# A fused Mamba scan on eight cores: finding, normalising and turning the second unit's token tiles at other places of the start

## The chip, the cores and the metric

The kernel runs as one program on all 8 cores of one Trainium2 chip. Every core has its own five engines: TensorE (PE in the profile), VectorE (DVE), ScalarE (ACT), GpSimd (POOL) and SyncE (SP), which only issues transfers. The metric is the device time of one execution in microseconds, set by the slowest core; lower is better.

## The reference, cut to what matters

```python
x1 = einsum('ij,bcj->bci', spiral_eye, x).transpose(0, 2, 1)   # a permutation of the 4096 tokens
x2 = flip(x1, axis=1)
def mamba(u, in_proj, conv_w, conv_b, x_proj, dt_w, dt_b, A_log, D, out_proj):
    x, z = split(u @ in_proj, 2)                    # 512 channels each
    x = silu(conv_b + sum(shifted(x, k) * conv_w[:, k] for k in range(4)))
    dt, Bs, Cs = split(x @ x_proj, [16, 32])
    delta = softplus(dt @ dt_w + dt_b)
    h = h * exp(delta[t] * A) + (delta[t] * x[t]) * Bs[t]   # for each token t: 512 channels x 16 states
    y[t] = sum_s(h * Cs[t]) + x[t] * D
    return (y * silu(z)) @ out_proj
m1 = mamba(layernorm(x1), ...); m2 = mamba(layernorm(x2), ...)
out = conv_w @ concat(despiral_eye @ m1, despiral_r_eye @ m2) + conv_b
```

There are 2 images of 256 channels and 4096 tokens; four cores share an image. Every core does the whole scan of both directions for its image and a quarter of the output tokens. `spiral_eye` is given as a dense 4096 x 4096 matrix of zeros and a single one in each row.

## The kernel before, in words

**Finding the tokens.** The permutation matrix is not multiplied out. For each of 32 tiles of 128 tokens, TensorE multiplies the tile's rows of `spiral_eye` (2 MB, loaded in 4 pieces of 512 KB each) with two columns that hold the places of the ones. This is the product `("f", i)`: 32 small bf16 matmuls (L728). ScalarE turns its result into row numbers in five small instructions (L898 to L906), GpSimd gathers the 128 token rows with an indirect transfer (`gather_x`, L1240), VectorE takes mean and variance (`moments`, L1321 and L1325), ScalarE normalises the tile in five instructions (`normalise`, L985 to L993), and TensorE turns it by 128 x 128 transposes (the product `("n", i)`, L734), which ScalarE takes into `x_in` (two instructions, L915).

**Units.** The scan runs over 16 units (8 chunks of 512 tokens in each of 2 directions). A unit needs four turned tiles (unit 0: tiles 0 to 3, unit 1: tiles 4 to 7). Ahead of its scan stand the products `x0` to `x3` (input projection, L776), `c0` to `c3` (the convolution as four diagonal matmuls, L786; ScalarE takes each at L930), the silu (`silu_x`, L1026, with a table load ahead of it and one behind it), `proj` (L792; taken at L942 and written to DRAM, from where the rows of B and C are loaded back as broadcasts, `load_b` L663 and `load_c` L672), and `d0` to `d3` (step sizes, L797; softplus in ScalarE L952, L1036, L1039; the end in VectorE, `step_sizes` L1314). GpSimd multiplies step sizes and x (`times_step`, L1208).

**Steps.** A unit has 16 steps; step g is counted over all units. A step has 4 blocks of 128 x 512. GpSimd makes the inputs of all 4 blocks (`bu`, L1270), ScalarE makes the decays (L1133), VectorE scans (L1335) and multiplies most blocks with C (L1341), GpSimd multiplies the rest (L1199), and TensorE sums over the states (`sum_block`, L810, three steps later). The ring of blocks is 5 deep. ScalarE may write the decays of a step's block only when VectorE is through with that block of the step before. Steps 1, 6 and 11 of a unit are those in which VectorE has one multiplication less.

**The order.** `Plan` writes the order of the products out by hand, and TensorE and ScalarE both follow it. All these products use two PSUM banks in turn, so a product waits until the one two places ahead of it has been taken. `plan.first` is the start, before step 0. After that `STEPS` says in which step of unit n the products of unit n + 1 stand; in a step TensorE makes two ahead of the sums and the others between them (`MAKE`), and ScalarE takes one in block 2 and the others in block 3 (`GRAB`). Before the change the start holds the search of all tiles 0 to 7, and tiles 4 to 7 of unit 1 are normalised, turned and taken there, between the products of unit 0. The last of GpSimd's gathers (`gather_x(7)`) and a wait for `("f", 7)` stand ahead of its first `bu`:

```python
            for i in range(EARLY_TILES - 1):
                gather_x(i)
            times_step(0, 0)
            gather_x(EARLY_TILES - 1)

            pool.wait_ge(made, took("f", EARLY_TILES - 1))
```

## Time and profile before

| what | value |
|---|---|
| median of 3 runs | 1908.65 us (1905.81 to 1909.76) |
| the profiled execution | 1905.59 us |
| its span on the slowest core (core 7) | 1903.8 us; the other cores 1895.6 to 1903.5 us |
| POOL, DVE, ACT, PE busy on core 7 | 91%, 89%, 76%, 73% of the span |
| mean busy share of the DMA queues of the spiral pieces and the B and C rows (q1) | 75.9% of 16 engines |

Times in the rows are microseconds from the start of the span of the core. A step of the scan takes some 6.8 us, a unit some 109 us, and the first scan instruction on core 7 begins at 125.21 us. The end behind the last scan takes under 40 us.

### The profile page before, as it was taken

The page shows a single profiled execution, that of the slowest core. Times are in us where ns is not written, and L with a number is a line of the kernel's source. Part 1 is how long each engine was busy: PE and PEld are TensorE (multiplying, and loading weights), DVE is VectorE, ACT ScalarE, POOL GpSimd, SP SyncE. Part 2 cuts the span into 40 slices and gives each one's busy share as a digit, 9 for nine tenths or more (in the row PEclk, how much of TensorE's full clock was granted, in tenths as well). Part 3 has the DMA queues.
Part 4 walks back from the last instruction along what each step waited for, and adds up shares of the span by engine and source line. Part 5 has one row for each costly group of instructions (what it writes and reads, how often), then busy time and mean ns, then how long its engine had stood idle before and what let it go on. Part 6 is the DMA issues. An engine that isn't in the chain of part 4 may idle for free.

```text
span 1903.8 us, 25032 instructions; the slowest of 8 cores (1895.6 to 1903.8 us)
## 1 busy us (share of the span) xinstructions
PE 1390.6 (73%) x7554; PEld 970.1 (51%) x7554; DVE 1703.1 (89%) x1891; ACT 1452.0 (76%) x3194; POOL 1733.7 (91%) x671
## 2 busy tenths in 40 slices
PE   1667786878868685775879776787879787776565
PEld 1224555555655564444556554555556555545444
DVE  0049999999999999989999999999999999999994
ACT  3367788777877878787887888788887888787763
POOL 0059999999999999999999999999999999999994
PEclk9868896866769697786768888877778777888798
DMA  8858888788888878878878879888888878887542
GB/s 257 288 159 267 248 265 262 224 274 267 245 255 249 268 241 255 252 237 254 250 259 241 258 245 279 255 245 255 251 252 253 258 245 258 264 252 217 179 166 83
DMA packets 149888, 463.22 MB, mean 243 GB/s; under 512 B 19920, under 2 KB 41680, under 8 KB 149744
## 3 DMA queue, kind: packets, MB, share of 16 engines
q1 hardware_dynamic: 141072, 444.59, 75.9%
q0 software_dynamic: 5120, 10.52, 1.9%
q10 hardware_dynamic: 3552, 6.42, 1.0%
q8 instruction: 62, 1.02, 0.2%
q14 instruction: 82, 0.67, 0.1%
HBM read 434.20 MB, written 27.26 MB: 242 GB/s over the span
## 4 chain that ended last, share of the span: by engine, by line
DVE 25%; issue 21%; PE 19%; POOL 13%; ACT 11%; DMA 8%; SPq 1%; DVEq 0%; ACTq 0%; POOLq 0%
DVE da_ps L1335 13%; POOL arena L1270 8%; PE g_ps L786 8%; DVE arena L1341 8%; DMA arena<-bc_scr 6%; PE y_ps L810 4%; POOL arena L1199 3%; ACT da_ps L1133 3%; DVE arena L1335 3%; PE g_ps L776 3%; DVE arena L1314 2%; PE g_ps L797 1%; PE y_ps L824 1%; DMA arena<-spiral_dram 1%; SPq L588 1%
## 5 line engine op out<-in xcount | busy, mean ns | idle before, releaser
L1270 POOL TENSOR_TENSOR arena<-arena 128x2048 f32<-128x2048 f32 x256 | 1159.4, 4529 | 13.4 <-PE y_ps L810 5.4
L1335 DVE TENSOR_TENSOR_SCAN da_ps<-da_ps,arena 128x512 f32<-128x512 f32 x708 | 879.2, 1273 | 59.9 <-ACT da_ps L1133 52.9
L1133 ACT ACTIVATE da_ps<-arena 128x512 f32<-128x512 f32 x1024 | 684.3, 684 | 17.5 <-ACT arena L915 0.5
L810 PEld LDWEIGHTS y_ps<-arena 128*128 128x128 f32 x4096 | 581.4, 167 | 137.0 <-issue 75.5
L810 PE MATMUL y_ps<-arena 128*128 128x128 f32 x4096 | 619.9, 319 | 31.4 <-POOL arena L1199 29.0
L1341 DVE TENSOR_TENSOR arena<-da_ps,arena 128x512 f32<-128x512 f32 x708 | 454.1, 671 | 1.3 <-DMA arena<-bc_scr 1.3
L1199 POOL TENSOR_TENSOR arena<-arena 128x512 f32<-128x512 f32 (+1 forms) x256 | 391.2, 1528 | 10.6 <-ACT arena L1000 6.1
L1335 DVE TENSOR_TENSOR_SCAN arena<-da_ps,arena 128x512 f32<-128x512 f32 x316 | 393.2, 1260 | 0.0
L786 PE MATMUL g_ps<-arena 128*128 128x512 f32 x512 | 256.6, 649 | 6.2 <-ACT arena L925 4.8
L1000 ACT ACTIVATE arena<-da_ps 128x2 f32<-128x2 f32 (+1 forms) x452 | 75.4, 167 | 195.3 <-DVE arena L1341 191.4
L977 ACT ACTIVATE arena<-arena 128x1024 f32<-128x1024 f32 x192 | 200.6, 1045 | 0.2 <-issue 0.2
L797 PE MATMUL g_ps<-arena 16*128 16x512 f32 x128 | 103.6, 944 | 87.8 <-ACT arena L942 79.7
L786 PEld LDWEIGHTS g_ps<-arena 128*128 128x128 f32 x512 | 100.2, 206 | 115.0 <-issue 105.6
L776 PE MATMUL g_ps<-arena 128*128 128x512 f32 x256 | 136.7, 685 | 25.8 <-ACT arena L925 21.5
L728 PE MATMUL g_ps<-arena 128*128 128x2 bf16 x1536 | 48.7, 164 | 132.3 <-issue 99.0
L1240 POOL DMA_INDIRECT arena<-x_tok_dram,rows x32 | 31.6, 987 | 104.1 <-ACT arena L906 100.5
L728 PEld LDWEIGHTS g_ps<-arena 128*128 128x128 bf16 x1536 | 46.7, 101 | 145.1 <-issue 125.5
L824 PE MATMUL y_ps<-arena 128*128 128x128 f32 x512 | 84.4, 329 | 48.2 <-ACT arena L1021 47.9
L824 PEld LDWEIGHTS y_ps<-arena 128*128 128x128 f32 x512 | 78.7, 238 | 58.6 <-issue 54.4
L1007 ACT ACTIVATE arena<-arena 128x1 f32<-128x1 f32 (+1 forms) x256 | 49.2, 192 | 72.8 <-DVE arena L1335 72.7
L776 PEld LDWEIGHTS g_ps<-arena 128*128 128x128 f32 x256 | 54.3, 224 | 88.2 <-issue 60.6
L792 PE MATMUL g_ps<-arena 128*48 128x512 f32 x128 | 82.0, 801 | 22.1 <-issue 22.1
(97 smaller groups left out, 1051.5 us busy)
## 6 DMA issues: line engine op xcount, KB each, us to landing
arena<-bc_scr SPq DMA_DIRECT2D x512, 512.0 KB, 6.6
arena<-spiral_dram SPq DMA_DIRECT2D x216, 512.0 KB, 9.2
arena<-despiral_dram SPq DMA_DIRECT2D x64, 512.0 KB, 7.4
y_scr<-arena SPq DMA_DIRECT2D x32, 512.0 KB, 9.6
xt_scr<-arena ACTq DMA_DIRECT2D x8, 512.0 KB, 8.6
xn_scr<-arena SPq DMA_DIRECT2D x32, 128.0 KB, 9.8
arena<-xt_scr SPq DMA_DIRECT2D x8, 512.0 KB, 9.2
arena<-in_proj_dram SPq DMA_DIRECT2D x2, 512.0 KB, 16.0
```

The lines of the kernel that those rows point to most:

```text
L728: m = nc.tensor.matmul(bank[:, 0:2], high, lay.places_bf[:, b], start=(b == 0), stop=(b == NT - 1))
L776: m = nc.tensor.matmul(bank, lay.w_in[:, k, col:col + P], moving, start=(k == 0), stop=(k == KD - 1))
L786: m = nc.tensor.matmul(bank, lay.conv_diag[:, j, a], x_pre[:, j, a:a + T], start=(a == 0), stop=(a == TAPS - 1))
L797: m = nc.tensor.matmul(bank, lay.w_dt[W:W + DTR, j * P:(j + 1) * P], proj[W:W + DTR], start=True, stop=True)
L810: m = nc.tensor.matmul(sums_at(q, b % KH), hb[g % RING][:, b, q * P:(q + 1) * P], ident, is_transpose=True, start=False, stop=last, skip_g ...
L824: m = nc.tensor.matmul(sums_at(q, k), xs[n % 2][:, at, q * P:(q + 1) * P], lay.skip_diag[n // NCH][:, at], start=(k == 0 and q % 2 == 0), ...
L977: nc.scalar.activation(piece, piece, ACT.Exp, scale=-3e38, accum_out=lay.zeros[:, p.cell:p.cell + 1]).then_inc(counted, 1)
L1133: nc.scalar.activation(da_ps[:, b], delta(n, k), ACT.Exp, scale=a_neg[n // NCH][:, k, st:st + 1]).then_inc(da_ready, 1)
L1199: nc.gpsimd.tensor_tensor(h, h, c_bc[g % C_RING][:, T:].unsqueeze(1).to_broadcast([P, BLOCKS - first, T]), ALU.mult).then_inc(hc_pool, 1)
L1270: nc.gpsimd.tensor_tensor(hb[g % RING].rearrange("p (s k) t -> p s k t", s=2), both, rows_b, ALU.mult).then_inc(bu_ready, 1)
L1335: nc.vector.tensor_tensor_scan(h, da_ps[:, b], hb[g % RING][:, b], where[:, st, k:k + 1], ALU.mult, ALU.add).then_inc(scanned, 1)
L1341: nc.vector.tensor_tensor(hb[g % RING][:, b], da_ps[:, b], c_bc[g % C_RING][:, b // 2 * T:(b // 2 + 1) * T], ALU.mult).then_inc(hc_vector, 1)
```

## The change

Tiles 5, 6 and 7 are searched (`("f", 5)` to `("f", 7)`) among the products of unit 0, ahead of `c3`, where `("f", 4)` moves ahead of `x2`. ScalarE normalises tiles 4 and 5 between the silu and the taking of `proj`, tile 6 after the taking of `proj`, and tile 7 between the two pairs of softplus. The four transposes of tiles 4 to 7 leave the start: they are made and taken in steps 0 and 1 of unit 0. The products of unit 1 therefore stand later in unit 0: `x0` to `x3` in steps 2 and 3 (before 0 and 1), `c0` in step 4, `c1` and `c2` in step 5, `c3` in step 6 (before one in each of steps 2 to 5), and the silu after step 6 (before after step 5); `proj` stays in step 7. GpSimd makes all eight gathers ahead of `times_step(0, 0)`, and VectorE all eight `moments` ahead of its first `step_sizes`. All other units are left as they are.

```diff
--- before.py
+++ after.py
@@ -46,12 +46,16 @@
 EARLY_RING = EYE_RING + 8
 C_LAG = 3
 SILU_AFTER = 5
+FIRST_SILU_AFTER = 6
 FLAG_UNIT = UNITS - 1
 
 
 
 STEPS = {0: [("x0", 1), ("x1", 1)], 1: [("x2", 1), ("x3", 1)], 2: [("c0", 1)], 3: [("c1", 1)], 4: [("c2", 1)], 5: [("c3", 1)],
          7: [("proj", 1)], 8: [("d0", 1), ("d1", 1)], 13: [("d2", 1), ("d3", 1)]}
+
+FIRST_STEPS = {0: [("n", 4), ("n", 5)], 1: [("n", 6), ("n", 7)], 2: [("x0", 1), ("x1", 1)], 3: [("x2", 1), ("x3", 1)], 4: [("c0", 1)],
+               5: [("c1", 1), ("c2", 1)], 6: [("c3", 1)], 7: [("proj", 1)], 8: [("d0", 1), ("d1", 1)], 13: [("d2", 1), ("d3", 1)]}
 MAKE = (2, 0, 9, 0)
 
 GRAB = (0, 0, 1, 9)
@@ -190,10 +194,9 @@
         self.again = again
         first = (block_products("x", 0) + block_products("c", 0) + [("proj", 0)] + block_products("d", 0))
         if not again:
-            first = ([("f", 0), ("f", 1), ("f", 2), ("n", 0), ("f", 3), ("n", 1), ("n", 2), ("n", 3)]
-                     + block_products("x", 0) + [("f", 4), ("c0", 0), ("c1", 0), ("f", 5), ("c2", 0), ("c3", 0), ("n", 4),
-                                                 ("proj", 0), ("n", 5), ("f", 6)] + block_products("d", 0)
-                     + [("f", 7), ("n", 6), ("n", 7)])
+            first = ([("f", 0), ("f", 1), ("f", 2), ("n", 0), ("f", 3), ("n", 1), ("n", 2), ("n", 3), ("x0", 0), ("x1", 0),
+                      ("f", 4), ("x2", 0), ("x3", 0), ("f", 5), ("c0", 0), ("f", 6), ("c1", 0), ("c2", 0), ("f", 7), ("c3", 0),
+                      ("proj", 0)] + block_products("d", 0))
         self.first = first
         self.products = first + [p for n in range(UNITS) for s in range(STEPS_PER_UNIT) for p in self.step(n, s)]
         self.index = {p: i for i, p in enumerate(self.products)}
@@ -203,7 +206,10 @@
         mine = []
         if not self.again:
             mine += [("f", i) for i, at in FIND_AT.items() if at == g and s in (7, 15)]
-        mine += [(kind, n + later) for kind, later in STEPS.get(s, []) if 0 <= n + later < UNITS]
+        if n == 0 and not self.again:
+            mine += FIRST_STEPS.get(s, [])
+        else:
+            mine += [(kind, n + later) for kind, later in STEPS.get(s, []) if 0 <= n + later < UNITS]
         if not self.again:
             mine += [("f", i) for i, at in FIND_AT.items() if at == g and s not in (7, 15)]
             mine += [("n", i) for i, at in TURN_AT.items() if at == g]
@@ -1079,25 +1085,19 @@
                 normalise(i)
                 take("n", i)
                 after("n", i)
-            for p in block_products("x", 0) + [("f", 4), ("c0", 0), ("c1", 0), ("f", 5), ("c2", 0), ("c3", 0)]:
+            for p in plan.first[plan.first.index(("x0", 0)):plan.first.index(("proj", 0))]:
                 take(*p)
             silu_x(0)
             nc.scalar.preload_act_table_set("natural_log_exp_and_others")
+
             normalise(4)
-            take("n", 4)
+            normalise(5)
             take("proj", 0)
             after("proj", 0)
-            normalise(5)
-            take("n", 5)
-            take("f", 6)
+            normalise(6)
             softplus_pair(0, 0)
+            normalise(7)
             softplus_pair(0, 2)
-            take("f", 7)
-            normalise(6)
-            take("n", 6)
-            normalise(7)
-            take("n", 7)
-            after("n", 7)
             act.wait_ge(a_ready, DIRS)
         else:
             act.wait_ge(cleared, 1)
@@ -1158,7 +1158,7 @@
                     if b == 1 and not again and g in COUNT_AT:
                         count(COUNT_AT[g])
                 assert not todo
-                if s == SILU_AFTER and (front or not again):
+                if s == (SILU_AFTER if n or again else FIRST_SILU_AFTER) and (front or not again):
                     if front:
                         silu_x(n + 1)
                     if not again and n >= NCH:
@@ -1247,10 +1247,9 @@
                                     element_offset=i * P * L).then_inc(value_got, 16)
 
         if not again:
-            for i in range(EARLY_TILES - 1):
+            for i in range(EARLY_TILES):
                 gather_x(i)
             times_step(0, 0)
-            gather_x(EARLY_TILES - 1)
 
             pool.wait_ge(made, took("f", EARLY_TILES - 1))
         else:
@@ -1356,16 +1355,10 @@
                 for k in range(KI):
                     m = nc.vector.tensor_scalar(lay.skip_diag[d][:, k], ident, d_skip[d][:, k:k + 1], None, ALU.mult)
             m.then_inc(cleared, 1)
-            for i in range(EARLY_TILES - 2):
+            for i in range(EARLY_TILES):
                 moments(i)
-        for j in (0, 1):
+        for j in range(KI):
             step_sizes(0, j, index["d" + str(j), 0])
-        if not again:
-            moments(EARLY_TILES - 2)
-        for j in (2, 3):
-            step_sizes(0, j, index["d" + str(j), 0])
-        if not again:
-            moments(EARLY_TILES - 1)
         for n in range(UNITS):
             front = n + 1 < UNITS
             for s in range(STEPS_PER_UNIT):
```

## Rows read from the trace of the kernel before

**Rows 1.** The page: its head and the busy times of core 7.

```profile
span 1903.8 us, 25032 instructions; the slowest of 8 cores (1895.6 to 1903.8 us)
...
PE 1390.6 (73%) x7554; PEld 970.1 (51%) x7554; DVE 1703.1 (89%) x1891; ACT 1452.0 (76%) x3194; POOL 1733.7 (91%) x671
```

**Rows 2.** Waits of POOL, 116 to 900 us: total, times, longest us.

```profile
POOL arena L1240 <- ACT arena L906: 6.8, 1, 6.8
POOL arena L1270 <- PE y_ps L810: 5.4, 6, 1.3
```

**Rows 3.** Waits of DVE, 125 to 900 us: total, times, longest us.

```profile
DVE da_ps L1335 <- ACT da_ps L1133: 28.0, 18, 4.5
```

**Rows 4.** Timeline of ACT on core 7: start us, duration us, instruction, idle before.

```profile
82.21 1.91 ACT L1026 ACTIVATE arena<-arena 128x2048 f32<-128x2048 f32 x1
...
86.39 0.60 ACT L993 ACTIVATE arena<-arena 128x256 f32<-128x256 f32 x1
...
94.11 0.59 ACT L942 ACTIVATE arena<-g_ps 48x512 f32<-48x512 f32 x1 [5.46 <-PE g_ps L792]
...
158.16 0.67 ACT L930 ACTIVATE arena<-g_ps,arena 128x512 f32<-128x512 f32 x1
...
162.20 1.91 ACT L1026 ACTIVATE arena<-arena 128x2048 f32<-128x2048 f32 x1
```

**Rows 5.** Timeline of PE on core 7.

```profile
72.00 0.94 PE L728 MATMUL g_ps<-arena 128*128 128x2 bf16 x32
...
87.72 6.35 PE L792 MATMUL g_ps<-arena 128*48 128x512 f32 x8
...
98.36 3.78 PE L797 MATMUL g_ps<-arena 16*128 16x512 f32 x4
...
134.39 7.14 PE L786 MATMUL g_ps<-arena 128*128 128x512 f32 x16
...
143.15 1.91 PE L810 MATMUL y_ps<-arena 128*128 128x128 f32 x16
...
164.21 5.30 PE L792 MATMUL g_ps<-arena 128*48 128x512 f32 x8 [3.95 <-issue]
```

**Rows 6.** Timeline of POOL on core 7.

```profile
106.20 2.34 POOL L1208 TENSOR_TENSOR arena<-arena 128x1024 f32<-128x1024 f32 x1 [5.25 <-DVE arena L1314]
...
116.33 8.97 POOL L1270 TENSOR_TENSOR arena<-arena 128x2048 f32<-128x2048 f32 x2
...
145.10 4.54 POOL L1270 TENSOR_TENSOR arena<-arena 128x2048 f32<-128x2048 f32 x1
```

**Rows 7.** Timeline of DVE on core 7.

```profile
111.78 1.41 DVE L1314 SCALAR_TENSOR_TENSOR arena<-g_ps,arena 128x512 f32<-128x512 f32 x2 [5.18 <-ACT arena L1039]
...
125.21 2.47 DVE L1335 TENSOR_TENSOR_SCAN da_ps<-da_ps,arena 128x512 f32<-128x512 f32 x2 [4.51 <-ACT da_ps L1133]
...
150.61 2.45 DVE L1335 TENSOR_TENSOR_SCAN da_ps<-da_ps,arena 128x512 f32<-128x512 f32 x2
...
166.42 2.46 DVE L1335 TENSOR_TENSOR_SCAN da_ps<-da_ps,arena 128x512 f32<-128x512 f32 x2 [2.19 <-ACT da_ps L1133]
```

**Rows 8.** Stretches, core 7: length, busy of PE, PEld, DVE, ACT, POOL; PEclk, DMA, GB/s.

```profile
98.00:124.00 26.00, 10.13 (x55) 4.05 (x52) 3.95 (x8) 14.53 (x37) 11.94 (x5) 0.50 0.25 75
...
128.00:160.00 32.00, 30.18 (x216) 19.03 (x215) 31.97 (x36) 23.19 (x58) 31.57 (x12) 1.00 0.84 255
```

**Rows 9.** Line L588, 40 to 60 us: the last twelve spiral pieces of the start.

```profile
L588 SPq DMA_DIRECT2D arena<-spiral_dram x12: 428/615/834, 42.9 to 50.2; - x12
...
DMA to landing us min/median/max: 7.3/15.1/19.0
```

**Rows 10.** Line L663, 90 to 130 us: the first four loads of B rows.

```profile
DMA to landing us min/median/max: 4.0/5.9/8.9
```

**Rows 11.** Timeline of POOL on core 3: its first inputs.

```profile
110.38 8.97 POOL L1270 TENSOR_TENSOR arena<-arena 128x2048 f32<-128x2048 f32 x2
```

**Rows 12.** Timeline of DVE on core 3: its last scan.

```profile
1855.66 1.27 DVE L1335 TENSOR_TENSOR_SCAN arena<-da_ps,arena 128x512 f32<-128x512 f32 x1
```

**Rows 13.** Timeline of DVE on core 7: its last scan.

```profile
1865.63 1.25 DVE L1335 TENSOR_TENSOR_SCAN arena<-da_ps,arena 128x512 f32<-128x512 f32 x1
```

## The prediction

> **What bounds the kernel now.** I read the page first: POOL and DVE are busy for 91% and 89% of core 7's span, ACT and PE for 76% and 73% [rows 1]. So the scan is shared by two engines that are both nearly full, and I looked at the waits of each. From its first `bu` to 900 us POOL is idle for some 5.4 us because of PE's sums and little else [rows 2], DVE for 28.0 us because of ACT's decays [rows 3]. Neither has room, so time can come from two places: the stretch before the scan starts, or less work of these two in the steps. The change takes nothing from POOL or DVE in the steps. What is left is the start: DVE scans first at 125.21 [rows 7], and POOL begins its first `bu` at 116.33 [rows 6]; until then they stand nearly idle.
>
> Does an earlier start reach the end? Two cores of this one execution answer. Core 3 begins `bu` at 110.38 and its last scan at 1855.66 [rows 11, 12]; core 7 begins at 116.33 and 1865.63 [rows 6, 13]. 5.95 us at the start are 9.97 us at the end, in the same direction: a start that comes sooner is not given back.
>
> The timelines of the start then show the chain. The silu ends at 82.21 + 1.91 = 84.12 [rows 4]; `proj` starts in PE only at 87.72 and takes 6.35 [rows 5]; `d0` starts at 98.36, 4.29 us behind `proj` [rows 5]; `times_step` runs in POOL at 106.20 to 108.54, and `bu` starts only at 116.33 [rows 6]. In each of these gaps stands work of unit 1: normalising and turning tile 4, then tile 5 and the search of tile 6, and at last the search of tile 7, for which POOL waits 6.8 us [rows 2] before the last gather.
>
> **The change, part by part (core 7).**
>
> *Searches moved ahead of the silu.* Two more searches (tiles 6 and 7) stand before `c3`; one takes 0.94 in PE [rows 5]. PE is never idle there, so the silu ends 1.9 later, at 86.0. Tile 7 is searched at about 77. Its pieces are the last of twelve issued from 42.9 to 50.2, and the longest took 19.0 to land [rows 9]: 69.2 at the latest, so no wait. The five small instructions of each search fit in ACT under the 3.5 us that a c product takes in PE (7.14 for two) [rows 5].
>
> *`proj` directly behind the silu.* In unit 0 `proj` started 0.10 after the silu (164.21 against 162.20 + 1.91) [rows 4, 5]. So it starts at 86.1 instead of 87.72. Its length is not settled: 6.35 here, 5.30 in unit 0 behind 3.95 idle [rows 5]. In the changed start PE idles from 81.8 to 86.1, 4.3 us, which is nearer to the second; I take 5.30 and keep 6.35 and 3.6 (eight matmuls of the rate of c: 7.14 / 16 each) as the ends. It ends at 91.4, 2.7 earlier than 94.07. Normalising tiles 4 and 5 hides under it: one takes 1.57 (tile 4: 85.42 to 86.99, the last of it in [rows 4]), the table is back at 87.3, both are done at 90.5.
>
> *`d0` behind `proj`.* The taking of `proj` costs 0.63 behind its end (94.07 to 94.70) [rows 4], and PE needs 0.1 more: `d0` at 92.1, against 98.36: 6.2 us gained. Tile 6 is normalised (1.57) behind the issue of the B and C rows (0.33), until 94.0, while PE makes `d0` (1.9) [rows 5]: nothing on the path. If that cover went, it would cost up to 1.6. Tile 7 needs 1.57 in the 2.49 us for which ACT waited for `d2`.
>
> *No search and no gather between `times_step` and `bu`.* `times_step` keeps its distance to `d0` (106.20 - 98.36 = 7.84), so it runs at 99.9 to 102.3, and `bu` follows at once: 102.3 instead of 116.33, **14.0 us earlier**. The B rows: issued at 96.39 before and now 2.7 earlier, they land 8.9 later at worst and 5.9 in the median [rows 10], so 102.6 at worst; bounds 0 to 0.3. The other gathers now run ahead of it, in idle time of POOL.
>
> *The first scan.* `step_sizes` of the second pair ended at 113.19 [rows 7], now at 107.0; the first `bu` is done at 106.8. The first scan begins at 107.0, 18.2 earlier, as tiles 6 and 7 no longer hold ACT before its first decays. But POOL moved by 14.0 only. It needs 33.3 us from the start of `bu` 0 to the end of `bu` 4 (116.33 to 149.64) [rows 6], all work but one wait for B rows. So `bu` 4 is ready at 135.6 and DVE, alone at 107.0 + 25.4 = 132.4 [rows 7], waits 3.2. Step 4 starts at 135.6 instead of 150.61: **15.0 us earlier**. What goes first behind the removed wait is thus POOL. From there on both run without a pause, and POOL's two waits for PE in steps 17 and 18 (1.03 and 1.31) take up the 1.0 by which POOL is the later.
>
> *What comes into steps 0 and 1.* Eight takings by ACT (0.4 each) and eight transposes. ACT is busy for 23.19 of 32 us in these steps [rows 8]; it loses here the takings of `x0` to `x3`, which are no shorter. Zero. If ACT were late at once, each us would be one for DVE.
>
> *Products of unit 1 later.* Step 5 now has two c products: PE has 7.1 + 1.9 for the sums of a step [rows 5], 9.0 in a step of 6.5. `c1` can start when ACT has taken `c0`, in step 4 at 137.2; `c2`, the sums and `c3` follow until 137.2 + 10.7 + 1.9 = 149.8. ACT wants `c3` 0.5 us into the step (158.16 before, in step 5) [rows 4]: at 149.7 now. So there is no slack left in PE here, but no wait of more than about 0.2.
>
> *The silu a step later.* It held up DVE for 2.19 before step 6 [rows 7]; now before step 7. The normalising of tile 8 is no longer just ahead of it (-1.57), but the step before it is the shorter kind (+0.6): 1.2 instead of 2.2. `proj` then runs 154.2 to 159.5 and the sums of step 4 until 161.4, while POOL wants them for `bu` 9 at 163.1. ACT reaches `proj` at 159.9. The step had slack of a whole step before, now it has 0.4 to 1.7. I count the gained 1.0 against small waits there: zero, from -1.0 to +3.
>
> **The sum.** 15.0 us. The profiled execution took 1905.6, 1.8 beyond its span, and would take 1890.6; it stands 3.0 below the median, so I go by the median: 1908.65 - 15.0 = **1893.7 us**.
>
> **Rivals.**
>
> *The moved products come late.* PE has no slack at `c3` and ACT little at `proj`; one us late in either is one us of DVE. With one c product (3.6) late, or `proj` at 6.35 in both places and the sums behind it at half pace (1.0 + 1.9, and 1 us of ACT), the gain is some 11: 1898. For it: 9.0 us of PE in a step of 6.5. Against: PE starts ahead of the step.
>
> *Slower: PE at its lower clock through steps 3 to 6.* The granted clock was 0.50 (1.2 GHz) in 98 to 124, where PE was busy for 10.13 of 26 us, and 1.00 (2.4 GHz) in 128 to 160 with 30.18 of 32 us busy [rows 8]. The change thins PE's work in steps 0 and 1. If the low clock stayed on, x products of 3.4, c products of 7.1, sums and skips of 3.9 would bring `c3` at about 173.5, 23.8 late: 1908.65 - 15.0 + 23.8 = 1917.5. It decides from 15 us of lateness, about four c products. Against it: PE is as busy from step 2 on as it was in 128 to 160, and all of those c products ran at the high clock.
> The Trainium skill says the same against this change ("TensorE: Matmul & The Clock Gate", Part 1: The HAM clock gate): the throttled state is the default, and only activity releases it, so a change that spreads PE's work thin must expect the low clock. The trace agrees for 98 to 124; no row shows steps 2 to 6 with the new order.
>
> *The gain is larger.* `proj` and `d0`, `d1` at the high clock would save up to 1.7 + 1.9 more: 1890.
>
> *No change.* The start is earlier, but something with a pace of its own (the spiral pieces, PE's sums) sets the later units and gives it back: 1908.7. Cores 3 and 7 speak against it [rows 11 to 13], and so do POOL's 5.4 us for PE in 780 us [rows 2].
>
> **How the numbers follow.** Forecast 0.58; late products 0.17; larger gain 0.12; no change 0.07; slower 0.06. About 0.2% (3.8 us) is what a measurement of this kernel tells from no change. Faster 0.58 + 0.17 + 0.12 = 0.87, same 0.07, slower 0.06. The range leaves out the last two and a bit of both neighbours: 1889 to 1901. The forecast's own range, from the ends of `proj` (+1.05, -1.7) and of steps 5 to 8 (+3, -1), is 1891 to 1898.
>
> **What would show it.** `proj` within 0.2 of the silu, at about 86; `bu` at 102 with no gather behind `times_step`; the first scan at 107 and step 4 at 136; one wait of DVE for POOL of some 3 us in steps 2 to 4; DVE's stall for the silu before step 7; no wait of PE for spiral pieces ahead of `c3`. I am wrong if the spiral pieces of tile 7 hold up `c3`, if the c products of steps 5 and 6 show the low clock or make ACT wait, or if the last scan moves by less than step 4 does.

## The result, and the profile after

The changed kernel takes **1894.87 us** (median of six runs, 1892.44 to 1899.92) against 1907.17 us for the kernel before on the same chip (six runs, 1904.52 to 1909.76): the medians are 12.3 us apart. The ratio is 0.994, 95% interval 0.9922 to 0.9958, which is 8 to 15 us. The forecast was 1893.7 us out of a gain of 15.0. The time lies inside the range and only 1.2 us off, and part of that is luck: the gain was taken 2.7 us too large, and the kernel before came out 1.5 us below the 1908.65 from which the forecast starts. A run in which one die took over 1% longer than the other at a lower granted clock is left out of all medians here.

The head of the page of the changed kernel, with its busy times (us, share of the span, instructions), and its costliest group on POOL:

```profile
span 1896.8 us, 25032 instructions; the slowest of 8 cores (1879.4 to 1896.8 us)
PE 1341.7 (71%) x7554; PEld 928.7 (49%) x7554; DVE 1705.3 (90%) x1891; ACT 1451.8 (77%) x3194; POOL 1734.1 (91%) x671
...
L1269 POOL TENSOR_TENSOR arena<-arena 128x2048 f32<-128x2048 f32 x256 | 1159.6, 4530 | 24.9 <-issue 22.3
```

POOL and DVE are as full as before [rows 1]; nothing in the steps became cheaper. The spans of the cores spread over 17.4 us here. The page shows core 5, but the forecast spoke of core 7, so I read core 7's start first.

PE of core 7 (start, duration, line, operation, tiles, count, idle time before it and what ended it), where [rows 5] are lines of the kernel before:

```profile
77.35 0.94 PE L734 MATMUL g_ps<-arena 128*128 128x2 bf16 x32
...
86.14 5.30 PE L798 MATMUL g_ps<-arena 128*48 128x512 f32 x8 [4.15 <-issue]
92.22 1.95 PE L803 MATMUL g_ps<-arena 16*128 16x512 f32 x4 [0.77 <-ACT arena L948]
```

`proj` starts at 86.14 in place of 87.72 and lasts 5.30 in place of 6.35; `d0` starts at 92.22 in place of 98.36. ACT of core 7, where [rows 4] stood:

```profile
84.13 1.91 ACT L1032 ACTIVATE arena<-arena 128x2048 f32<-128x2048 f32 x1
...
91.48 0.59 ACT L948 ACTIVATE arena<-g_ps 48x512 f32<-48x512 f32 x1 [1.14 <-PE g_ps L798]
```

POOL of core 7 [rows 6]: `times_step`, then `bu` 0 at once, with no gather between them.

```profile
98.52 2.34 POOL L1208 TENSOR_TENSOR arena<-arena 128x1024 f32<-128x1024 f32 x1 [17.58 <-DVE arena L1313]
101.26 9.00 POOL L1269 TENSOR_TENSOR arena<-arena 128x2048 f32<-128x2048 f32 x2 [0.40 <-DMA arena<-bc_scr]
```

DVE of core 7 [rows 7]: the second pair of step sizes, the first scan, the scans that open steps 4 and 7, and the last scan.

```profile
104.10 1.41 DVE L1313 SCALAR_TENSOR_TENSOR arena<-g_ps,arena 128x512 f32<-128x512 f32 x2 [5.73 <-ACT arena L1045]
105.81 2.47 DVE L1334 TENSOR_TENSOR_SCAN da_ps<-da_ps,arena 128x512 f32<-128x512 f32 x2 [0.30 <-POOL arena L1269]
...
132.50 2.47 DVE L1334 TENSOR_TENSOR_SCAN da_ps<-da_ps,arena 128x512 f32<-128x512 f32 x2 [1.21 <-POOL arena L1269]
...
153.89 2.47 DVE L1334 TENSOR_TENSOR_SCAN da_ps<-da_ps,arena 128x512 f32<-128x512 f32 x2 [1.84 <-ACT da_ps L1133]
...
1842.93 1.25 DVE L1334 TENSOR_TENSOR_SCAN arena<-da_ps,arena 128x512 f32<-128x512 f32 x1
```

So `bu` 0 came 15.07 earlier on this core, step 4 came 18.1 earlier, and the last scan 22.7 [rows 13]. Core 3's last scan came only 3.4 earlier (1852.26 against 1855.66 [rows 12]). One core is no measure of 12 us at the end. For everything that follows I therefore read the same instructions in the timelines of all eight cores, took each behind the first product of unit 0 on its own core, and averaged over the cores (us):

| kernel | bu 0 | first scan | step 4 | step 9 | step 16 | step 32 | step 255 | POOL idle ahead of bu 1–8 / 9–16 |
|---|---|---|---|---|---|---|---|---|
| before | 60.0 | 67.5 | 92.9 | 128.5 | 179.5 | 292.0 | 1802.8 | 2.4 / 0.5 |
| changed | 46.1 | 50.7 | 77.5 | 114.8 | 166.8 | 280.4 | 1790.4 | 3.9 / 1.3 |
| changed minus before | −13.9 | −16.8 | −15.4 | −13.7 | −12.7 | −11.6 | −12.4 | +1.5 / +0.8 |

The gain at step 4 is as forecast. By step 16 2.7 us of it are gone, from there to the last step it stays within about 1 us, and what is left is what the times show at the end (the mean of the eight spans falls from 1900.2 to 1888.2, 12.0). **The stretch to explain is step 4 to step 16.** There POOL's idle time ahead of its `bu` grew by 2.3 us, and `bu` 16 itself moved by 11.6 (172.2 to 160.6) where `bu` 0 had moved by 13.9.

What POOL and DVE wait for there is clearest on core 0. Its POOL (`bu` 5), its DVE (the C product of step 4 and the scan that opens step 7), and then the issues in SP's queue:

```profile
135.35 4.53 POOL L1269 TENSOR_TENSOR arena<-arena 128x2048 f32<-128x2048 f32 x1 [2.98 <-issue]
```

```profile
136.81 1.29 DVE L1340 TENSOR_TENSOR arena<-da_ps,arena 128x512 f32<-128x512 f32 x2 [3.16 <-DMA arena<-bc_scr]
...
157.09 2.47 DVE L1334 TENSOR_TENSOR_SCAN da_ps<-da_ps,arena 128x512 f32<-128x512 f32 x2 [3.08 <-ACT da_ps L1133]
```

```profile
114.72 2.98 SPq L606 DMA_DIRECT2D arena<-spiral_dram  x4
121.90 0.33 SPq L669 DMA_DIRECT2D arena<-bc_scr  x1
122.35 1.13 SPq L678 DMA_DIRECT2D arena<-bc_scr  x1
```

And the windows of core 0 (stretch, length, busy us of PE, PEld, DVE, ACT and POOL with counts, granted clock, DMA share, GB/s):

```profile
110.00:120.00 10.00, 6.88 (x39) 3.46 (x40) 10.00 (x12) 7.67 (x20) 10.00 (x4) 0.50 0.99 251
120.00:130.00 10.00, 10.00 (x46) 6.62 (x45) 9.92 (x11) 6.34 (x15) 9.53 (x5) 0.90 1.02 260
130.00:140.00 10.00, 10.00 (x63) 5.74 (x62) 5.66 (x6) 4.78 (x12) 7.02 (x4) 0.81 0.78 233
```

The B row of `bu` 5 goes into the buffer that `bu` 3 reads, so SP issues it as `bu` 3 ends (117.35 + 4.53), at 121.90; four pieces of the spiral matrix went out ahead of it at 114.72, and the DMA engines are busy for 0.99 and 1.02 of the time. POOL is through with its work before at 132.37, the last part of the row lands at 135.23 by the semaphore's records, and POOL starts at 135.35, 13.45 behind the issue. DVE gets the C row at 136.81, 14.46 behind its issue; the slowest B row of the start took 8.9 [rows 10]. In the chain of waits of core 0 this link is the step itself (start, us, who):

```profile
117.35 4.53 POOL arena L1269
121.90 10.47 DMA arena<-bc_scr
132.37 2.97 issue
135.36 3.87 POOL arena L1269
```

The kernel before has the same link on core 0, a little shorter. Its SP and its POOL:

```profile
131.85 2.11 SPq L600 DMA_DIRECT2D arena<-spiral_dram  x4
137.90 0.33 SPq L663 DMA_DIRECT2D arena<-bc_scr  x1
```

```profile
149.21 4.52 POOL L1270 TENSOR_TENSOR arena<-arena 128x2048 f32<-128x2048 f32 x1 [0.80 <-issue]
```

There the row had 11.31 us, and POOL waited 0.80. In the mean over the cores POOL's idle time ahead of `bu` 5 was 0.2 and ahead of `bu` 8 0.9; now they are 1.2 and 2.1.

All of POOL's added idle time is of this kind. On all eight cores of the changed kernel, every wait of over 0.1 us ahead of `bu` 1 to 16 ended 0.12 or 0.13 us behind the last landing of its B row; in the kernel before all but one did. The rows of `bu` 5, 8, 11 and 14 stand behind four spiral pieces each: they land 10.4 to 11.6 us behind their issue (medians over the cores), before 9.2 to 9.8, while most of the others take 4 to 7 in both kernels. The order of the transfers is the same in both. What differs in the mean of the cores is how busy the DMA engines are in the 5 to 10 us behind the issue of the row of `bu` 5: 0.97 now, 0.69 before. That this is why the rows take longer is likely, and no run sets it alone.

### The profile page after: what moved, and what is told of

Same layout as the page of the kernel before. It is cut to its first block, busy times and chain, and to the rows that moved or that the text cites. A ratio compares the mean times of both kernels' runs of the same rounds, so it can differ in the third digit from the quotient of the medians.

```text
span 1896.8 us, 25032 instructions; the slowest of 8 cores (1879.4 to 1896.8 us)
## 1 busy us (share of the span) xinstructions
PE 1341.7 (71%) x7554; PEld 928.7 (49%) x7554; DVE 1705.3 (90%) x1891; ACT 1451.8 (77%) x3194; POOL 1734.1 (91%) x671
## 3 DMA queue, kind: packets, MB, share of 16 engines
q8 instruction: 62, 1.02, 0.2%
## 4 chain that ended last, share of the span: by engine, by line
POOL 31%; DMA 25%; issue 16%; DVE 12%; PE 8%; ACT 6%; SPq 1%; POOLq 0%; DVEq 0%; ACTq 0%
DMA arena<-bc_scr 23%; POOL arena L1269 23%; DVE da_ps L1334 6%; POOL arena L1199 6%; DVE arena L1340 4%; ACT da_ps L1133 2%; PE g_ps L792 2%; PE y_ps L816 2%; PE g_ps L803 1%; DVE arena L1334 1%; DMA arena<-spiral_dram 1%; PE g_ps L782 1%; SPq L594 1%; DVE arena L1313 1%; POOL arena L1208 1%
## 5 line engine op out<-in xcount | busy, mean ns | idle before, releaser
L816 PE MATMUL y_ps<-arena 128*128 128x128 f32 x4096 | 591.8, 308 | 44.4 <-POOL arena L1199 42.9
L816 PEld LDWEIGHTS y_ps<-arena 128*128 128x128 f32 x4096 | 550.2, 161 | 147.8 <-issue 68.3
L792 PE MATMUL g_ps<-arena 128*128 128x512 f32 x512 | 237.8, 608 | 11.3 <-ACT arena L931 11.3
L803 PE MATMUL g_ps<-arena 16*128 16x512 f32 x128 | 98.9, 903 | 84.6 <-ACT arena L948 72.4
L782 PE MATMUL g_ps<-arena 128*128 128x512 f32 x256 | 135.5, 678 | 24.9 <-ACT arena L931 22.0
L792 PEld LDWEIGHTS g_ps<-arena 128*128 128x128 f32 x512 | 94.0, 193 | 110.4 <-issue 96.2
L798 PE MATMUL g_ps<-arena 128*48 128x512 f32 x128 | 87.6, 850 | 37.9 <-issue 37.9
L830 PE MATMUL y_ps<-arena 128*128 128x128 f32 x512 | 78.9, 314 | 50.0 <-ACT arena L1027 50.0
L830 PEld LDWEIGHTS y_ps<-arena 128*128 128x128 f32 x512 | 73.3, 224 | 59.9 <-issue 53.9
L782 PEld LDWEIGHTS g_ps<-arena 128*128 128x128 f32 x256 | 54.4, 224 | 86.5 <-issue 59.5
```

The lines of the kernel that those rows point to most:

```text
L782: m = nc.tensor.matmul(bank, lay.w_in[:, k, col:col + P], moving, start=(k == 0), stop=(k == KD - 1))
L792: m = nc.tensor.matmul(bank, lay.conv_diag[:, j, a], x_pre[:, j, a:a + T], start=(a == 0), stop=(a == TAPS - 1))
L803: m = nc.tensor.matmul(bank, lay.w_dt[W:W + DTR, j * P:(j + 1) * P], proj[W:W + DTR], start=True, stop=True)
L816: m = nc.tensor.matmul(sums_at(q, b % KH), hb[g % RING][:, b, q * P:(q + 1) * P], ident, is_transpose=True, start=False, stop=last, skip_g ...
L830: m = nc.tensor.matmul(sums_at(q, k), xs[n % 2][:, at, q * P:(q + 1) * P], lay.skip_diag[n // NCH][:, at], start=(k == 0 and q % 2 == 0), ...
```

## The experiments

Two theories were on the table. **The rows theory**: POOL's first `bu` sets everything behind it, and 2 to 3 us are given back because rows of B and C now come late behind spiral pieces. **The products theory** (the prediction's rival): the products of unit 1, later by two steps, make ACT and DVE late in steps 5 to 8. Steps are given behind the first product, in the mean over eight cores, as in the table above.

**The changed kernel itself, again**, on another chip and beside the search part, the products a step earlier and the pieces a step later.

> The changed kernel again, as the measure for the three beside it on this chip: about 12 us below the kernel before, first bu at 98 to 101 us, DVE waits for C rows in step 4 and for the silu before step 7.

Measured: 1893.59 us (1890.98 to 1897.81), before 1909.6, ratio 0.9911 (0.9882 to 0.994). Step 4 at 78.1, step 16 at 166.9: the second execution loses 2.2 us in the same stretch (−14.8, then −12.6), and a third one, on a further chip (below), 1.8 (−15.3, then −13.5). The times alone are 16.0 and 10.2 us below the kernel before on these two chips, so they do not exclude a gain of 15.0; what repeats is the loss of 1.8 to 2.7 us between step 4 and step 16.

**The search part alone.** All eight searches stand ahead of the silu as in the changed kernel; the turning stays in the start, and `STEPS` and the place of the silu are the old ones for unit 0 too. Two of the places of the edit:

```diff
-                      ("proj", 0)] + block_products("d", 0))
+                      ("n", 4), ("proj", 0), ("n", 5)] + block_products("d", 0) + [("n", 6), ("n", 7)])
...
-        if n == 0 and not self.again:
-            mine += FIRST_STEPS.get(s, [])
-        else:
-            mine += [(kind, n + later) for kind, later in STEPS.get(s, []) if 0 <= n + later < UNITS]
+        mine += [(kind, n + later) for kind, later in STEPS.get(s, []) if 0 <= n + later < UNITS]
```

> One part alone: tiles 5 to 7 searched and gathered early, but tiles 4 to 7 turned at their old places of the start and unit 1's products in their old steps. By my working: silu 1.9 us later than before, d0 0.9 us earlier in its gap, no 7.8 us between times_step and bu, so bu 0 is 6.8 us earlier than before; ACT still turns tiles 6 and 7 ahead of its first decays, so the first scan and step 4 are only 4.7 us earlier: some 4.7 us below the kernel before, with no loss in steps 4 to 16. Rival, that POOL's start alone counts: 6.8 us below. Rival, that the searches were the whole of it: 12 us below.

Measured: 1907.68 us (nine runs, 1902.39 to 1914.0), ratio 0.9977 (0.9948 to 1.0007), so no gain that is clear of noise, where 4.7 us had been expected. `bu` 0 is at 52.4, 7.6 earlier than before, but the first scan only at 63.5: tiles 6 and 7 still hold ACT ahead of the first decays. Core 0's DVE:

```profile
107.44 1.41 DVE L1314 SCALAR_TENSOR_TENSOR arena<-g_ps,arena 128x512 f32<-128x512 f32 x2 [5.73 <-ACT arena L1042]
115.38 2.47 DVE L1335 TENSOR_TENSOR_SCAN da_ps<-da_ps,arena 128x512 f32<-128x512 f32 x2 [6.53 <-ACT da_ps L1134]
```

The gain is 3.9 us at step 4 and 3.7 at step 16. What `bu` 0 is ahead beyond that is worth nothing while the decays are late.

**The turning part alone.** The tiles are normalised under `proj` and `d` and turned in steps 0 and 1, but searches 5 to 7, the moments of tiles 6 and 7 and the last gather stay where they were. One of the places of the edit:

```diff
-            for i in range(EARLY_TILES):
+            for i in range(EARLY_TILES - 1):
                 gather_x(i)
             times_step(0, 0)
+            gather_x(EARLY_TILES - 1)
```

> The other part alone: tiles 4 to 7 are turned in steps 0 and 1 and unit 1's products stand later as in the change, but tiles 5 to 7 are searched, and 6 and 7 gathered, where they were before. Proj directly behind the silu gives 3.6 us, no n5 ahead of d0 some 2 more, and the wait for the search of tile 7 ahead of the first bu stays: bu 0 some 6 to 7 us earlier than before, and step 4 with it. As the search part alone gave 3.9 us at step 4, a sum of two independent parts would be 10 to 11; the change gave 15. If the two parts hide each other's waits, this run falls short of 15 - 3.9 = 11.

Measured: one execution, 1920.76 us, before 1906.44 on that chip. That time is not a verdict on the part: cores 0 to 3 ran at a mean granted clock of 0.73 and 0.74 (more below), and the last step comes at 1796.9 on cores 4 to 7 and at 1805.0 in the mean of all eight. The start can be read: `bu` 0 at 53.5 (−6.5), step 4 at 84.8 (−8.1). Step 16 at 173.8 (−5.7) is less sure, as cores 0 to 3 had the lower clock by then. The search for tile 7 is now in the way by itself, as POOL of core 5 shows:

```profile
93.62 2.33 POOL L1210 TENSOR_TENSOR arena<-arena 128x1024 f32<-128x1024 f32 x1 [3.27 <-DVE arena L1316]
102.74 0.99 POOL L1242 DMA_INDIRECT arena<-x_tok_dram,rows  x1 [6.79 <-ACT arena L912]
103.76 8.98 POOL L1272 TENSOR_TENSOR arena<-arena 128x2048 f32<-128x2048 f32 x2
```

The two parts give 3.9 and 8.1 at step 4, 12.0 together, and the whole change 15.4. **They are not additive**: each removes one of two parallel waits ahead of the first scan, and the last 3 or so come only when both are gone.

**The products a step earlier.** Tiles 4 to 7 are all turned in step 0, so `x0` follows in step 1, and `c1`, `c2`, `c3` have a step each.

```diff
-FIRST_STEPS = {0: [("n", 4), ("n", 5)], 1: [("n", 6), ("n", 7)], 2: [("x0", 1), ("x1", 1)], 3: [("x2", 1), ("x3", 1)], 4: [("c0", 1)],
-               5: [("c1", 1), ("c2", 1)], 6: [("c3", 1)], 7: ...
+FIRST_STEPS = {0: [("n", 4), ("n", 5), ("n", 6), ("n", 7)], 1: [("x0", 1), ("x1", 1)], 2: [("x2", 1), ("x3", 1)], 3: [("c0", 1)],
+               4: [("c1", 1)], 5: [("c2", 1)], 6: [("c3", 1)], 7: ...
```

> All four tiles are turned in step 0 and unit 1's products stand one step later than of old, not two: x0, x1 in step 1, x2, x3 in 2, c0 to c3 in 3 to 6, silu after step 6. No step has two c products. If the lack of slack in PE at c3 costs time in the changed kernel (1.2 us on cores 0 and 1 of its profile), this gives 0 to 1.2 us back and no core waits for c3. Rival, that four turned tiles in step 0 hold up the decays of step 1: 1 to 2 us slower than the changed kernel, with DVE waiting for ACT in step 1.

Measured: 1895.88 us (1889.61 to 1911.29), ratio 0.9938 (0.9905 to 0.997), beside 1893.59 for the changed kernel. No core's ACT waits for `c3`, but none did in the changed kernel beside it either; DVE's waits for ACT of 0.5 to 1.1 come up in step 2 instead. Step 4 at 78.2, step 16 at 165.7 (changed: 166.9, and 166.0 to 166.9 over its three executions). At most 1.2 us, and no gain in the time that can be measured. By itself this does not tell the two theories apart, as moving the pieces (next) gives no more; the table behind the experiments does.

**The spiral pieces of step 4 a step later.**

```diff
 RELOAD_AT = reload_steps()
+RELOAD_AT[5] = RELOAD_AT.pop(4) + RELOAD_AT.get(5, [])
```

> As the changed kernel, but the four spiral pieces (2 MB) of tile 10 are issued in step 5, behind the B rows of step 5 and the C rows of step 4, not ahead of them in step 4. If these pieces are what makes the rows late, DVE's wait for C rows in step 4 (0.6 to 3.2 us on seven cores) and POOL's wait ahead of bu 5 go, and the time falls by 1 to 2 us. Rival, that the transfers of steps 2 to 5 together are more than the DMA engines carry: the wait moves to step 5 or 6 and the time is the same within 1 us.

Measured: 1890.32 us (1888.73 to 1902.37), ratio 0.9887 (0.9845 to 0.993), the lowest on that chip. SP of core 0 and then DVE of core 0: the pieces go out behind the rows of step 4, and the product behind its opening scan finds the C row there.

```profile
121.17 0.32 SPq L670 DMA_DIRECT2D arena<-bc_scr  x1
122.01 0.32 SPq L679 DMA_DIRECT2D arena<-bc_scr  x1
122.38 2.11 SPq L607 DMA_DIRECT2D arena<-spiral_dram  x4
```

```profile
130.48 2.47 DVE L1335 TENSOR_TENSOR_SCAN da_ps<-da_ps,arena 128x512 f32<-128x512 f32 x2 [1.48 <-POOL arena L1270]
132.85 1.27 DVE L1341 TENSOR_TENSOR arena<-da_ps,arena 128x512 f32<-128x512 f32 x2
```

The step from 4 to 5 shortens to 7.1, from between 7.9 and 8.34 in the changed kernel's three executions, and POOL's idle time ahead of `bu` 5 goes to 0.0, from between 0.8 and 1.2. So the pieces were the cause of those two waits, though 0.5 comes back ahead of `bu` 6. Step 16 comes 1 us earlier than in the changed kernel beside it (165.9 against 166.9) and 0.1 earlier than in the best of its three executions; `bu` 8 still waits for 0.7, behind the next pieces.

**Both sets of pieces a step later.** The same line, and `RELOAD_AT[8] = RELOAD_AT.pop(7) + RELOAD_AT.get(8, [])`. It ran beside the changed kernel a third time.

> The changed kernel, unaltered, as the measure for the two beside it on this chip: 12 to 16 us below the kernel before.

> The changed kernel with the spiral pieces of tile 10 issued in step 5 in place of 4 and those of tile 11 in step 8 in place of 7, each time behind the B rows and C rows of that step. The first move alone took POOL's wait for B rows ahead of bu 5 (0.8 to 1.2 us in the mean of eight cores) to 0; if the pieces are the cause, the wait ahead of bu 8 (1.6 to 2.1 us) goes too, POOL stands idle for some 1.5 us less in steps 1 to 8, and the time falls by 1 to 2.5 us. Rival, that the rows come late because the engines are full whatever the order: the wait moves to bu 9 or later and nothing is gained.

Measured: changed 1897.81 us (1892.12 to 1900.87), before 1908.01, ratio 0.9945 (0.9929 to 0.9961); pieces twice 1894.55 us (1888.44 to 1904.88), ratio 0.9928 (0.9902 to 0.9953). POOL's idle time ahead of `bu` 1 to 8 falls from 3.3 to 1.4. It comes back behind that: 2.2 in place of 0.9 ahead of `bu` 9 to 16. POOL of core 0, one `bu` that now waits for PE's sums:

```profile
157.49 4.55 POOL L1271 TENSOR_TENSOR arena<-arena 128x2048 f32<-128x2048 f32 x1 [1.67 <-PE y_ps L818]
```

Step 16 stands at 165.7 against 166.0, so the second move paid nothing that can be seen. Cores 4 to 7 of this profile ran at a mean granted clock of 0.78. The waits for sums ahead of `bu` 9 stand on cores 0, 4 and 5, and all three had a granted clock of 0.81 (last section) for 15 us or more from about 120 on, while cores 2, 3, 6 and 7, which had it for 4 us at most there, have no wait ahead of `bu` 9. That points at the clock and not at the moved pieces; it is not shown.

**The two together**, products a step earlier and the pieces of step 4 a step later.

> All four tiles turned in step 0, one c product a step, and the pieces of tile 10 in step 5. As PE's extra 3.5 us in step 5 were given back by step 16, the easier order for PE should give nothing of its own; the time should be that of the moved pieces alone, 1 to 2 us below the changed kernel. Rival, that each saves its own: 2 to 3 us below.

Measured: 1893.54 us (1889.43 to 1898.31), ratio 0.9917 (0.9903 to 0.9931), against 1897.81 for the changed kernel on the same chip. It has the earliest step 16 of all (165.2). The three kernels with later pieces read 3.3, 3.3 and 4.3 us below the changed kernel on their chip, but every one of these intervals overlaps with that of the changed kernel. The direction is consistent; that any of them beats it is not shown.

**What DVE waits for between the opening of step 4 and that of step 16** tells the two theories apart (us, mean of eight cores, waits of over 0.1 us by what ended them):

| kernel | rows of C | ACT | POOL | step 4 to step 16 |
|---|---|---|---|---|
| before | 0.4 | 2.8 | 0.8 | 86.6 |
| changed, three executions | 2.0, 1.6, 1.9 | 3.0, 3.2, 2.3 | 1.4, 1.0, 1.3 | 89.3, 88.8, 88.4 |
| products a step earlier | 1.2 | 2.4 | 1.0 | 87.5 |
| pieces of step 4 later | 0.7 | 3.0 | 0.9 | 87.5 |
| the two together | 0.5 | 2.5 | 1.1 | 86.9 |

In the mean of its three executions the changed kernel waits 1.5 us more for rows of C, 0.4 more for POOL, whose own added waits are for rows of B, and 0.1 more for ACT, through which late products would reach DVE. The rows theory holds for nearly all of the loss. The easier order of the products lowers the waits for rows too, for a reason that is open, and with both moves the stretch is about as long as before the change.

**Doses.** Whose late start is carried to the end? Three kernels add work to one engine each and leave the rest. Each position below is from one execution. POOL: two extra products of 128x1024 ahead of `times_step`.

```diff
+            for i in range(2 if n == half == 0 and not again else 0):
+                nc.gpsimd.tensor_tensor(y_tok..., delta_half(n, half), xs[n % 2][:, blocks], ALU.mult).then_inc(dose, 1)
+                pool.wait_ge(dose, i + 1)
```

> The changed kernel with two more products of 128 x 1024 in POOL ahead of times_step (2.34 us each in the profile, 4.7 in all; their result is not used). ACT, PE and the tiles are left as they are. My account says that POOL's first bu sets the scan once the start is short: the first bu, step 4 and the last scan all come 4.7 us later than in the changed kernel (step 4 at 82.5 us behind the first product of unit 0 in place of 77.5 to 78.1, mean over cores). Rival, that ACT's first decays or the arrival of B and C rows set it: step 4 moves by less than 2.

The dose on core 7, and the `bu` behind it:

```profile
95.28 4.76 POOL L1210 TENSOR_TENSOR arena<-arena 128x1024 f32<-128x1024 f32 x2 [17.60 <-DVE arena L1318]
...
102.62 8.97 POOL L1274 TENSOR_TENSOR arena<-arena 128x2048 f32<-128x2048 f32 x2
```

Measured (one execution): 1901.74 us, before 1906.44. Against the mean of the changed kernel's three profiles, `bu` 0 is 4.7 later, step 4 4.7, step 16 3.5, step 32 3.6, the last step 5.8. Of the 5.8, 2.2 came up behind step 32; cores 0 and 1 of this execution had the granted clock of 0.81 (last section) for some 600 us. What the late start of POOL is seen to carry on is 3.5 of 4.7.

ACT: five extra copies of 128x1024 ahead of the first decays.

```diff
+            for i in range(5):
+                nc.scalar.activation(y_tok..., lay.delta_low..., ACT.Copy).then_inc(dose, 1)
+                act.wait_ge(dose, i + 1)
```

> The changed kernel with five more copies of 128 x 1024 in ACT ahead of its first decays (0.95 to 1.05 us each, some 5.5 in all with their waits; their result is not used). If POOL is ahead of nothing and DVE has only the 1.4 us of slack that the profile shows before step 4, the first scan is 5 later and step 4 some 4 later than in the changed kernel. If the slack is the 3.2 us of my working, step 4 is 2.3 later. If POOL or the B and C rows alone set steps 0 to 4, step 4 does not move.

The dose in ACT of core 7, and what DVE does with it:

```profile
101.15 5.41 ACT L1105 ACTIVATE arena<-arena 128x1024 f32<-128x1024 f32 x5
```

```profile
107.39 2.47 DVE L1340 TENSOR_TENSOR_SCAN da_ps<-da_ps,arena 128x512 f32<-128x512 f32 x2 [5.21 <-ACT da_ps L1139]
```

Measured (one execution): 1896.36 us. First scan 4.7 later than in the changed kernel, step 4 3.5, step 9 2.1, step 16 1.2, the last step 1.3, which is within the spread of the changed kernel's own profiles (1786.6 to 1790.4). DVE's late start is worked off.

PE: `c2` of unit 1 is made twice, 3.5 us more in step 5.

```diff
+                for _ in range(2 if (kind, n) == ("c2", 1) and not again else 1):
```

> The changed kernel with the eight matmuls of c2 of unit 1 made twice in step 5 (3.5 us more of PE at its full clock; the second pass overwrites the first). The prediction says that PE has no slack at c3: steps 5 to 8 then take 3.5 us more than in the changed kernel, with ACT waiting for c3 in step 6. Rival, that PE has a step of slack: no change in steps 5 to 8.

The waits of ACT, core 7, 125 to 165 us (who, for whom, us in total, times, longest), of this kernel and then of the changed one. ACT takes a c product at L937 here and at L936 there; L936 here is the small copy ahead of the taking of `c3`:

```profile
ACT arena L937 <- PE g_ps L793: 3.0, 2, 2.8
ACT arena L936 <- PE g_ps L793: 0.8, 1, 0.8
```

```profile
ACT arena L936 <- PE g_ps L792: 0.4, 1, 0.4
```

Measured (one run counted): 1895.51 us. ACT waits 2.8 for `c2` now and 0.8 ahead of `c3`, and DVE's steps 5 and 6 are 1.2 and 0.9 longer (7.73 and 9.03 against 6.49 and 8.16), not the 3.5 expected. Steps 4 to 9 take 38.2 in place of 36.4 to 37.3, but steps 9 to 16 take 50.7 in place of 51.5 to 52.3, and step 16 is at 166.6 (changed: 166.0 to 166.9). It is given back by step 16: DVE's wait for POOL ahead of step 13 falls to 0.6, from between 1.0 and 1.4.

## Why the prediction was right, and where its size was off

**Products, `proj` and `d0`: right.** `proj` 0.10 behind the silu at 86.14 (forecast 86.1), and 5.30 long as taken; `d0` at 92.22 (92.1). Searches 6 and 7 cost their 1.9 and had no wait for pieces.

**`times_step`, `bu` 0 and the first scan: right, a little low on core 7.** 98.52, 101.26 and 105.81 against 99.9, 102.3 and 107.0, because `times_step` followed `d0` by 6.30 and not by 7.84. The mean over the cores of `bu` 0, −13.9, is the forecast −14.0.

**One wait of DVE for POOL by step 4, and step 4 15.0 earlier: right in place.** The wait was 1.21 on core 7 in place of 3.2, since the wait of `bu` 2 for its B row shrank (2.5 to 0.43). Step 4 moved by −15.4 in the mean of the cores, near the forecast of 15.0, but by 18.1 on core 7, from which the forecast was worked out. Core 7 of the kernel before had one of the two long waits of `bu` 2 (2.5; the mean of the cores was 1.1), and the forecast kept it.

**`c3`, the silu and `proj` of unit 1: right in place, too small in size.** On core 7 ACT waited for 0.4 for `c2`, the second product of step 5, and not for `c3`. The silu held DVE for 1.84 before step 7 (forecast 1.2), and for 3.08 on core 0. Only cores 0 and 1 waited for `c3` (1.16 and 1.25), and only there were the c products of steps 4 to 6 made at a granted clock of 0.81; the two later executions of the changed kernel, with no such clock at this place, have no wait for `c3` and a wait for the silu of 1.8 to 2.0. PE and ACT of core 0:

```profile
135.26 8.58 PE L792 MATMUL g_ps<-arena 128*128 128x512 f32 x16
...
145.77 4.38 PE L792 MATMUL g_ps<-arena 128*128 128x512 f32 x8
```

```profile
150.18 0.22 ACT L935 ACTIVATE arena<-arena 128x12 f32<-128x12 f32 x1 [1.16 <-PE g_ps L792]
```

So PE has just enough time at `c3` when the granted clock is 1.00, as the forecast said, and not at 0.81. The slower rival wanted c products at the low clock, 7.1 each; PE of core 7 has two of them in 7.04 and one in 3.60:

```profile
134.55 7.04 PE L792 MATMUL g_ps<-arena 128*128 128x512 f32 x16
...
143.17 3.60 PE L792 MATMUL g_ps<-arena 128*128 128x512 f32 x8
...
151.68 5.13 PE L798 MATMUL g_ps<-arena 128*48 128x512 f32 x8 [2.38 <-issue]
```

So that rival fell: the clock of 0.50 was there only in the first steps (0.50 in 110 to 120 above, 0.90 in 120 to 130). The prediction had named c products that make ACT wait as a sign of being wrong, and this came to 0.4 on core 7 and cost what the table above shows for ACT.

**The step that failed: "15.0 us earlier. ... From there on both run without a pause".** They did not. The waits for rows of B and C in steps 4 to 8 stood in the sum with zero. They measured up to 2.98 and 3.16 us on one core. In the mean over the cores POOL's idle time grew by 1.5 us ahead of `bu` 1 to 8 and by 0.8 ahead of `bu` 9 to 16; the 2.3 are what `bu` 16 has lost against `bu` 0 (13.9 to 11.6), and the 12.3 of the medians lie between the two. That these waits are late rows is shown by the landings and by the table. That the spiral pieces ahead make them late is shown for the waits ahead of `bu` 5 and `bu` 8 and for the C row of step 4, which went when those pieces were moved; it is argued for `bu` 11, whose pieces were never moved, and its wait stayed (0.4 before, 0.5 to 1.2 in the changed kernel and with products or pieces moved). Two signs that the prediction gave for being wrong came true with this: ACT's wait above, and a last scan that moves by less than step 4 does (−12.4 and −15.4 in the mean). Of its rivals, "no change" had this mechanism, spiral pieces that give the start back, at more than five times the size. I had asked of the changed steps what they do to PE and ACT, and not what slack a row has whose buffer comes free only two `bu` ahead, behind four pieces of 512 KB and with the DMA engines already full.

**Also wrong: "one us late in either is one us of DVE".** The doses refute it. Of a late PE in step 5 (+3.5) nothing is left at step 16, of a late ACT ahead of the first scan (4.7 at the first scan) 1.2, of a late POOL (4.7) 3.5, and only the last is there at the end beyond the spread. So the late-products rival was priced by a rule that does not hold, and that its gain of 11 lies close to the 12.3 is chance: DVE waited only 0.1 us more for ACT over these steps.

**The two cores that the forecast read were a weak witness.** 5.95 us at the start were 9.97 at the end [rows 11 to 13], and I took that as proof that the start is carried. In the changed kernel core 7 reaches the last scan 9.3 us ahead of core 3 (1842.93 and 1852.26), before it was 10.0 behind. Both ran at nearly the same mean granted clock there (0.829 and 0.830), so the clock does not explain it, and why two cores differ by this much is open. What carries the claim is the POOL dose and the mean over eight cores.

## What to carry to other kernels

When two engines are both about nine tenths full, a shift of the start is worth what the one that sets the pace *behind* the start gets of it. Find that engine with a dose of work on each, not from who waits in the first steps. Price the small transfers that stand behind large ones in the same queue: here such rows took back about 2 of 15 us. And where single cores scatter by more than the gain, read positions inside the program, averaged over cores, rather than the ends of one.

## What was new about the chip

PE has a third granted clock in these records, 0.8125, beside the 0.50 and 1.00 of [rows 8]; 0.8125 of 2.4 GHz is 1.95 GHz. In most profiles it comes on one or more pairs of neighbouring cores, in pieces of up to 55 us with 0.50 between them, while the other cores keep to 1.00 and 0.50. On one core it adds up to anything from 3 us to some 1200 of 1900; the second execution of the changed kernel has none of it on any core. The eight matmuls of a c product take 4.38 us at it in place of 3.60 (above). In the turning-alone kernel, cores 0 to 3 had it for the longest, 1144 to 1198 us each. The windows of 1000 to 1100 us of cores 0 and 4 (columns as above):

```profile
1000.00:1100.00 100.00, 88.39 (x434) 62.13 (x434) 96.77 (x105) 81.41 (x173) 96.27 (x37) 0.73 0.82 250
```

```profile
1000.00:1100.00 100.00, 72.56 (x410) 50.14 (x409) 97.37 (x105) 82.95 (x173) 99.17 (x37) 0.86 0.84 249
```

A matmul record takes 0.204 us (88.39 / 434) in place of 0.177 (72.56 / 410), and POOL is idle for 3.7 us of 100 in place of 0.8. Steps 16 to 255 took 1634.6 to 1642.0 us on cores 0 to 3 and 1623 to 1627 on cores 4 to 7. In two other kernels the cores that have it also take longer from step 16 on: cores 0 and 1 of the kernel with pieces a step later 1637.4 and 1633.6, its other six 1616.7 to 1624.8, and cores 4 to 7 of the one with both sets moved 1632.1 to 1633.5, the others 1618.5 to 1625.1. In the changed kernel's profile they do not: cores 0 and 1, with some 250 us of it, took 1625.5 and 1626.9, core 3 with none 1626.7. So it is not what spreads the cores there. The spans spread over 17.4 us with it and over 19.7 (1873.3 to 1893.0) in the second execution, without it. Nothing here sets this clock on purpose.

The Trainium skill ("TensorE: Matmul & The Clock Gate", Part 1: The HAM clock gate) describes such a third level, 13/16 or 1.95 GHz, as a limit on peak current which takes a whole die once a third core of it runs dense matmuls. The trace agrees on the level; but here it also came on two cores of a die, 0 and 1 of the changed kernel, while the other two did not have it.
